# Criss-cross attention: ScalarE and GpSimd share the high parts of the row tiles in another way

**Profiler page.** The page is one execution under the profiler, slowest core; times in us unless marked ns, Lnnn a source line. Parts: engine busy times, 40 slices in busy tenths (PEclk is TensorE's granted clock), DMA queues, the critical chain, the costliest instruction groups (busy, mean ns, idle before and its releaser), DMA issues.

```text
span 531.7 us, 11913 instructions; the slowest of 8 cores (526.1 to 531.7 us)
## 1 busy us (share of the span) xinstructions
PE 403.5 (76%) x3984; PEld 250.5 (47%) x3984; DVE 389.9 (73%) x556; ACT 327.9 (62%) x628; POOL 248.7 (47%) x189
## 2 busy tenths in 40 slices
PE   0000000079999999997887989999999999999997
PEld 0000000073454543666877955555555555555553
DVE  0099978973557666888788787778777877777773
ACT  0000000002479998876786898888888888888882
POOL 0000000006255556979899874565455555555430
PEclk9999999999999999999898989999999999999999
DMA  7999999921999874833777448777777878787872
GB/s 217 332 331 334 341 329 341 284 80 66 280 318 369 300 248 188 268 130 110 210 204 231 132 129 255 226 237 231 230 239 236 239 232 232 220 235 224 233 215 81
DMA packets 33514, 124.11 MB, mean 233 GB/s; under 512 B 3760, under 2 KB 4528, under 8 KB 27184
## 3 DMA queue, kind: packets, MB, share of 16 engines
q1 hardware_dynamic: 31824, 121.65, 72.7%
q10 hardware_dynamic: 1632, 1.70, 1.2%
HBM read 106.56 MB, written 16.78 MB: 232 GB/s over the span
## 4 chain that ended last, share of the span: by engine, by line
PE 65%; DMA 10%; DVE 10%; issue 6%; ACT 5%; POOL 3%; ACTq 0%; DVEq 0%; POOLq 0%; SPq 0%
PE banks L709 21%; PE banks L554 10%; PE banks L713 10%; DVE region L936 8%; DMA region<-x_chan_dram 6%; PE banks L669 5%; PE banks L568 5%; PE banks L673 5%; PE banks L671 4%; DMA scal<-bqk_dram 4%; ACT tail L809 3%; PE banks L663 2%; POOL region L484 1%; POOL region L476 1%; PE banks L529 1%
## 5 line engine op out<-in xcount | busy, mean ns | idle before, releaser
L484 POOL TENSOR_SCALAR parts<-feed,scal 128x1024 f16<-128x1024 f32 (+1 forms) x49 | 75.0, 1530 | 70.2 <-DMA feed<-x_cols_dram 67.6
L709 PE MATMUL banks<-wv_high,work 128*128 128x512 f16 x256 | 97.7, 382 | 0.0
L709 PE MATMUL banks<-wv_low,work 128*128 128x512 f16 x256 | 97.5, 381 | 0.0
L852 ACT ACTIVATE banks<-feed 64x512 f32<-64x512 f32 x128 | 75.6, 590 | 0.8
L1130 DVE SCALAR_TENSOR_TENSOR resb<-banks,bias_out 128x512 f32<-128x512 f32 x64 | 44.2, 691 | 40.5 <-PE banks L713 39.1
L535 PE MATMUL banks<-small,group_f 128*128 128x4 f32 x2 | 0.6, 350 | 94.0 <-DVE small L917 94.0
L842 ACT ACTIVATE banks<-region 128x512 f32<-128x512 f32 x64 | 68.6, 1073 | 1.6
L1042 DVE SCALAR_TENSOR_TENSOR parts<-feed,scal,parts 128x1024 f16<-128x1024 f32 x47 | 65.2, 1388 | 1.9 <-POOL parts L484 1.6
L713 PE MATMUL banks<-wv_high,work 128*128 128x512 f16 x256 | 65.7, 379 | 0.0
L447 POOL TENSOR_SCALAR wv_high<-resb,small 128x512 f16<-128x512 f32 x4 | 2.8, 694 | 121.9 <-DMA resb<-wv_dram 121.9
L860 ACT ACTIVATE work<-banks 128x512 f16<-128x512 f32 x64 | 38.2, 597 | 29.3 <-PE banks L673 29.3
(11 more groups left out here) (164 smaller groups left out, 1142.9 us busy)
## 6 DMA issues: line engine op xcount, KB each, us to landing
region<-x_chan_dram SPq DMA_DIRECT2D x32, 1024.0 KB, 21.4
feed<-x_cols_dram SPq DMA_DIRECT2D x64, 512.0 KB, 4.2
tail<-x_chan_dram SPq DMA_DIRECT2D x17, 1024.0 KB, 21.9
out_dram<-resb SPq DMA_DIRECT2D x64, 256.0 KB, 4.4
feed<-x_rows_dram SPq DMA_DIRECT2D x20, 512.0 KB, 4.6
resb<-x_rows_dram SPq DMA_DIRECT2D x8, 512.0 KB, 4.7
tail<-x_chan_dram SPq DMA_DIRECT2D x12, 256.0 KB, 18.3
region<-x_rows_dram SPq DMA_DIRECT2D x4, 512.0 KB, 7.4
```

The source lines that it names most:

```text
L484: nc.gpsimd.tensor_scalar(x_high(f)[:, rows], tile_at(f)[:, rows], alpha, 1.0, ALU.mult, ALU.mult).then_inc(x_high_pool, 1)
L709: pe.matmul(out_bank[n % 3], y_high[n % 2][:, k * P:(k + 1) * P], right[:, k], start=False, stop=False, skip_group_check=True)
L852: last = nc.scalar.activation(out_bank[n % 3][w2 * OWN:(w2 + 1) * OWN], tile_at(f)[0:OWN, w2], ACT.Copy, scale=W_SCALE)
```

**Old kernel.**

| what | value |
|---|---|
| time, median of 3 runs | 531.91 us (531.27 to 547.85) |
| the profiled execution: time, and span of its slowest core | 533.35 us, 531.7 us |
| spans of the eight cores | 526.1 to 531.7 us |
| busy share of the span: TensorE, VectorE, ScalarE, GpSimd | 76%, 73%, 62%, 47% |

**Reference program.**

```python
def _criss_cross(q, k, v):
    e_row = einsum('bchw,bchi->bihw', q, k)
    e_col = einsum('bchw,bcjw->bjhw', q, k)          # its diagonal set to -inf
    attn = softmax(concatenate([e_row, e_col], 1), 1)
    a_row, a_col = attn[:, :w], attn[:, w:]
    return einsum('bihw,bchi->bchw', a_row, v) + einsum('bjhw,bcjw->bchw', a_col, v)

# x: (4, 512, 128, 128) f32, Wq, Wk: (64, 512), Wv: (512, 512), n = group_norm(x, 32 groups)
q, k, v = Wq n + bq, Wk n + bk, Wv n + bv
out = x + _criss_cross(q, k, v)
```

**Modification.** Tiles 8 to 31 follow a pattern of three. Before, GpSimd made both rows of a tile whose number is divisible by three, and for the two other tiles ScalarE made the first row and GpSimd the second. Now, of three tiles, GpSimd makes one in whole (remainder 0), ScalarE makes one in whole (remainder 1), and one is shared by rows (remainder 2). GpSimd issues nothing for a tile that ScalarE makes, and the counts that others wait for follow from the parts. Tiles 0 to 7 and the column tiles stay with GpSimd.

```diff
-        def pool_makes_both(f):
-            return f < AHEAD or f < ROW_PAIRS and f % 3 == 0 or f >= ROW_PAIRS
+        def act_part(f):
+            return slice(0, (0, 2, 1)[f % 3] if AHEAD <= f < ROW_PAIRS else 0)
+        def pool_part(f):
+            return slice(act_part(f).stop, 2)
         def act_highs(f):
-            return sum(not pool_makes_both(f2) for f2 in range(f + 1))
+            return sum(act_part(f2).stop > 0 for f2 in range(f + 1))
+        def pool_highs(f):
+            return sum(pool_part(f2).start < 2 for f2 in range(f + 1))
...
             def high(f):                       # GpSimd
+                rows = pool_part(f)
+                if rows.start == 2:
+                    return
                 wait_tile(pool, f)
                 wait_parts_free(pool, f)
-                rows = slice(0 if pool_makes_both(f) else 1, 2)
                 nc.gpsimd.tensor_scalar(x_high(f)[:, rows], tile_at(f)[:, rows], alpha, 1.0, ALU.mult, ALU.mult
                                         ).then_inc(x_high_pool, 1)
...
             def high_row(f):                   # ScalarE
                 wait_tile(act, f)
                 wait_parts_free(act, f)
-                nc.scalar.activation(x_high(f)[:, 0], tile_at(f)[:, 0], ACT.Copy, scale=alpha
+                rows = act_part(f)
+                nc.scalar.activation(x_high(f)[:, rows], tile_at(f)[:, rows], ACT.Copy, scale=alpha
                                      ).then_inc(x_high_act, 1)
...
             def split_rows(f):                 # VectorE
-                dve.wait_ge(x_high_pool, f + 1)
-                if not pool_makes_both(f):
+                if pool_part(f).start < 2:
+                    dve.wait_ge(x_high_pool, pool_highs(f))
+                if act_part(f).stop:
                     dve.wait_ge(x_high_act, act_highs(f))
                 low(f)
```

More of the change, by code:

```diff
@@ L497, in _ @@
                 high(f)
-                pool.wait_ge(x_high_pool, f + 1)
+                pool.wait_ge(x_high_pool, pool_highs(f))
                 nc.gpsimd.tensor_scalar(tile_at(f), tile_at(f), alpha, 1.0, ALU.mult, ALU.mult).then_inc(x_scaled, 1)
@@ L880, in _ @@
                 for g in splits_at(f):
-                    if not pool_makes_both(g):
+                    if act_part(g).stop:
                         high_row(g)
@@ L1106, in split_columns @@
             def split_columns(n):
-                dve.wait_ge(x_high_pool, ROW_PAIRS + n + 1)
+                dve.wait_ge(x_high_pool, pool_highs(ROW_PAIRS + n))
                 low(ROW_PAIRS + n)
```

**Forecast.** GpSimd was taken as the row stage's fullest engine, with two linked waits allowing at most about 8 us and about half given back: 531.9 - 8 + 4 = 528 us, range 523.5 to 532.5 us.

**After the run.** About level: a run takes 0.43% less time than it did.

The changed kernel takes 528.9 us (median) against 531.91 us: a ratio of 0.9957, with a 95% interval of 0.9944 to 0.997. That is 2.3 us less by the ratio, within 2%, and inside the range of 523.5 to 532.5 us; the forecast point was 528. In some executions of every kernel the cores of one die ran at a lower clock and took some 3% longer (547.85 us before, 546.41 after), and the ratio leaves these out.

What follows compares the result with a forecast made beforehand.

Steps and rivals of the forecast that it cites:

- GpSimd is the fullest engine of the row stage: Row stage, about 245 to 305 us: GpSimd busy 55.6 us of 60, TensorE 50.0, VectorE 48.9, ScalarE 45.0.
- 8.5 to 12 us of GpSimd's work go: Row stage: eight second rows leave GpSimd, priced at 1.06 to 1.53 us each, 8.5 to 12 us in all.
- the 45 that I expected: Row stage: GpSimd's busy time falls from 55.6 to about 45 us once the eight second rows go.
- at most about 8 us can be had: Row stage: VectorE's 8.0 us wait for GpSimd and TensorE's 6.5 us for VectorE shrink together, gaining at most about 8 us.
- about half of it is given back: Row stage: 4 us of the 8 lost, with three engines near 49 to 50 us and ScalarE's extra half row before copies.
- ScalarE pays 1.05 to 1.45 us for a whole tile: Row stage: ScalarE's whole tile costs 1.05 to 1.45 us against 0.73 for one row, adding 2.5 to 6 us.
- The way to a slower kernel of 535 us: Row stage: ScalarE's longer piece delays row-sum copies, TensorE's 3.5 us wait doubles, stage 3 us longer; no separate chance given.
- TensorE, VectorE and ScalarE are then all near 49 to 50 us: Row stage after the change: these three engines are each busy near 49 to 50 us, and every tile passes through all.
- the column stage behind it stays as it is: Column stage, after the row stage: TensorE is full there, so its time does not change.

**Why the prediction was right, and which term was off.**

Direction and size held: 528 us was predicted, 528.9 measured, 2.3 us (0.43%) faster by the ratio of runs side by side. The row stage below is the time from GpSimd's first scaling of probabilities to the end of ScalarE's last copy of row sums; the "27 low parts" are VectorE's, of tiles 5 to 31. On most cores TensorE's clock fell to 1.2 GHz for 3.4 us within this stage, and on a few it stayed at 2.4 GHz (a steady clock). The steps one by one:

- **That GpSimd is the fullest engine of the row stage, and that the gain comes from what it gives up.** Right, and this is the main cause of the measured outcome. Before the change, GpSimd worked on a cycle of 7.34 us for three tiles, without a gap where the clock was steady; the change took one piece out of it, and the cycle became 6.68 us. The row stage went from 69.8 to 67.6 us, and from 69.2 to 66.2 us on cores with a steady clock. With a piece of the same size put back into GpSimd's queue, on data that nobody waits for, the stage was 69.2 us again with a steady clock, and the kernel took 531.91 us, a ratio of 1.0019 to the kernel before.
- **That 8.5 to 12 us of GpSimd's work go.** Here a term was mis-sized. I priced the eight rows that GpSimd no longer makes with the means of their form, 1.06 to 1.53 us. Those means mix rows of 1.66 us and rows of 0.69 us, and all that the change removes are of 0.69 us in an undisturbed cycle (behind a fall of the clock, one of the eight took 1.73), so 5.5 us go. The timeline had it; the table of means didn't. GpSimd's busy time in 245 to 305 us fell by 6.75 us (55.61 to 48.86), to 49 us and not to the 45 that I expected.
- **That at most about 8 us can be had, as VectorE's waits for GpSimd and TensorE's for VectorE shrink together, and about half of it is given back.** The sum, 4 us gained, was near the measured 2.3 to 3.0, but in part by luck: both terms were too large, and the second had another reason. The two waits shrank by 4.0 us (8.0 to 4.0) and 2.0 us (6.5 to 4.5). I gave back because all four engines would be near their limit and, above all, for ScalarE's longer pieces ahead of its copies. These pieces cost nothing that can be measured: with GpSimd's rows dropped and ScalarE left at one row for each tile, the kernel took 528.33 us and the stage 67.7 us, as with the change. What the traces show in its place is VectorE: its 27 low parts lengthened by 2.6 to 3.1 us in all. In the 19 us that begin 10.8 us into the stage nothing was gained: 233 matmuls before, 233 after, with VectorE up from 15.87 to 18.50 us busy. Behind them the new cycle holds, and the 3.0 us of a core with a steady clock are 5.5 less about 2.5. That VectorE's longer low parts are what cost these 2.5 us is read from this match in size and place; no run priced it alone.
- **That ScalarE pays 1.05 to 1.45 us for a whole tile.** Measured 1.16 us, against 0.72 us for a row.
- **The way to a slower kernel of 535 us**, in which ScalarE's longer pieces double the 3.5 us that TensorE waits for ScalarE's copies: this wait was 4.6 us on the slowest core, and the change was still faster.
- **That TensorE, VectorE and ScalarE are then all near 49 to 50 us in 245 to 305 us**: 49.1 and 49.7 us for TensorE and ScalarE, but 53.2 for VectorE, since I held its 48.85 us fixed.
- **That the column stage behind it stays as it is.** Right: 223.2 to 224.4 us before, 223.2 to 224.0 after.

What is shown and what isn't: that GpSimd's queue set the pace before is shown by putting the piece back. That VectorE alone sets it afterwards is not so: with 4.8 us of its low parts left out, the stage fell by 2.4 us, and leaving out the same work in the kernel before gained 2.7 us with a fall of the clock and 3.7 without, since GpSimd's piece beside it went from 1.66 to 1.12 us. The two engines hold each other up, and between them they set the pace in both kernels. How much of VectorE's longer low parts could be saved with GpSimd's work unchanged was not measured by itself; only which tile is given away was varied. ScalarE can be given in whole the tiles whose number leaves 2 when divided by three, in place of those that leave 1, which is the same amount of work. It took 525.28 us and 44.2 us of low parts instead of 48.3. Half of that kernel's lead of 3.0 us in the stage is the clock, told below; why its order suits VectorE better is left open.

**What to carry to other kernels.**

Price the piece that goes by its records in the timeline, not by the mean of its form, and by the shorter of them: here the same row took GpSimd 0.69 or 1.66 us, and when the piece of 1.66 us was removed, the next one grew from 1.04 to 2.00 us. Work taken off GpSimd doesn't relieve VectorE by itself: its low parts took 48.3 us in place of 45.7 with one choice of tiles and 44.2 with the other. Look at VectorE's mean for the same instruction before and after. Which of several equal pieces is moved can be worth more than the move itself: here the choice was worth 0.6% of the kernel's time, about half of it through the clock, and the move 0.4%.

**What the runs showed of the hardware that was not expected.**

GpSimd's pieces come mostly in two lengths, 0.97 us apart whatever their size (0.69 and 1.66, 1.04 and 2.00, 1.12 and 2.09 us), while VectorE's low parts spread from 1.27 to 2.14 us. Where VectorE's low part beside it was cut to one row, GpSimd's row took 1.12 us and not 1.66: the addition shrank with VectorE's instruction. It was 0.97 us beside a low part that takes 1.27 us by itself, and 0.43 us beside one that takes 0.73, so 0.30 us less than VectorE's own time in both. The Trainium skill, "SBUF — State Buffer", section "Who interferes with whom", describes an exclusive hold: who issues first has the shared ports for the whole instruction, and the other is blocked. By that rule the addition is VectorE's time and not a share of GpSimd's; the trace agrees, with the same 0.97 us for pieces of 0.69 and of 1.12 us and 0.43 beside the shorter low part, though no run here shows who held what at which moment.

TensorE's clock was part of the result. In the changed kernel seven of eight cores fell from 2.4 to 1.2 GHz for 3.4 us early in the row stage, at 250.5 us on core 7, right behind an idle stretch of TensorE of 2.4 us (247.8 to 250.2). The windows view of that core, cut around it:

```profile
238.00:248.00 10.00, 7.91 (x115) 7.00 (x112) 8.11 (x7) 6.97 (x9) 10.00 (x7) 1.00 0.22 68
248.00:252.00 4.00, 1.79 (x20) 1.82 (x21) 4.00 (x4) 1.55 (x3) 4.00 (x4) 0.81 0.67 209
252.00:254.00 2.00, 2.00 (x22) 2.00 (x21) 2.00 (x3) 1.02 (x1) 2.00 (x2) 0.53 0.69 205
```

With the other tile given to ScalarE the idle stretch at this place was 1.4 us, and no core fell in the row stage. The one core of the changed kernel that did not fall had the same 2.4 us of idleness, and before the change, with 2.1 us at this place on all eight cores, six fell and two did not; so it isn't this alone. The fall costs the changed kernel 1.4 us of its stage (67.6 against 66.2), and the kernel before only 0.6 us (69.8 against 69.2), though five of its six fallen cores fell twice within the stage. So part of what GpSimd gave back was lost to the clock: 2.2 us were gained on cores with the fall, and 3.0 us with a steady clock.
